# Self-attention scores of a head pair over alternating row halves and four banks

## The edit

The four score banks are S0 to S3. The scores of a pair are issued together: for each query half, the even head's matmul (rows 0 to 63) and then the odd head's (rows 64 to 127), each into the bank of its head. Two pairs are in flight. Transposes use bank T0 and attend bank O0; the second names for T and O, which only work outside the self-attention heads uses, become S2 and S3. The loop goes over pairs, and the order on TensorE, VectorE and ScalarE is moved to match.

```diff
--- before.py
+++ after.py
@@ -693,7 +693,8 @@
         gl, m = sb("gl", [P, B, FC, S]), sb("m", [P, B, FC, S])
         y = sb("y", [P, B, S])
 
-        bS, bT, bO = ([bank(f"{n}{i}") for i in range(2)] for n in "STO")
+        bS = [bank(f"S{i}") for i in range(4)]
+        bT, bO = [bank("T0"), bS[2]], [bank("O0"), bS[3]]
         bR, bW = bank("R"), bank("W")
 
         ca_in, ff_in, stored = sem("ca_in"), sem("ff_in"), sem("stored")
@@ -813,38 +814,46 @@
                                             start=True, stop=True)
                 last.then_inc(proj_done, 1)
 
-            def scores(h):
-                b, p2, lo = h // HEADS, h % HEADS // 2, h % 2 * DH
-                if h >= 2:
-
-                    pe.wait_ge(exp_done, h - 1)
-                if h % HEADS == 0:
+            def scores(J):
+
+                b, p2 = J // PAIRS, J % PAIRS
+                if J == 1:
+
+                    pe.wait_ge(ln_done, 1)
+                if J >= 2:
+
+                    pe.wait_ge(exp_done, 2 * J - 2)
+                if p2 == 0:
                     pe.wait_ge(q_evac, b * 4 + 4)
                     pe.wait_ge(kv_evac, b * 8 + 8)
                 for t in range(QT):
-                    last = nc.tensor.matmul(bS[h % 2][:, t * S:(t + 1) * S], q[lo:lo + DH, b % 2, p2, t * P:(t + 1) * P],
-                                            k[lo:lo + DH, b % 2, p2, :], start=True, stop=True)
-                last.then_inc(s_done, 1)
+                    for e in range(2):
+                        lo = e * DH
+                        last = nc.tensor.matmul(bS[(2 * J + e) % 4][:, t * S:(t + 1) * S],
+                                                q[lo:lo + DH, b % 2, p2, t * P:(t + 1) * P],
+                                                k[lo:lo + DH, b % 2, p2, :], start=True, stop=True)
+                        if t == QT - 1:
+                            last.then_inc(s_done, 1)
 
             def transposes(h):
-                if h >= 2:
-                    pe.wait_ge(t_evac, h - 1)
+                if h >= 1:
+                    pe.wait_ge(t_evac, h)
                 pe.wait_ge(norm_done, h + 1)
                 for kt in range(QT):
                     for t in range(QT):
-                        last = nc.tensor.transpose(bT[h % 2][:, kt * S + t * P:kt * S + (t + 1) * P],
+                        last = nc.tensor.transpose(bT[0][:, kt * S + t * P:kt * S + (t + 1) * P],
                                                    pr[:, h % RINGP, t, kt * P:(kt + 1) * P], eye[:])
                 last.then_inc(t_done, 1)
 
             def attend(J):
                 b, p2 = J // PAIRS, J % PAIRS
-                if J >= 2:
-                    pe.wait_ge(o_evac, J - 1)
+                if J >= 1:
+                    pe.wait_ge(o_evac, J)
                 pe.wait_ge(t_evac, 2 * J + 2)
                 for kt in range(QT):
                     for e in range(2):
                         h = 2 * p2 + e
-                        last = nc.tensor.matmul(bO[J % 2][e * DH:(e + 1) * DH, 0:S], v[:, b % 2, kt, h * DH:(h + 1) * DH],
+                        last = nc.tensor.matmul(bO[0][e * DH:(e + 1) * DH, 0:S], v[:, b % 2, kt, h * DH:(h + 1) * DH],
                                                 prT[:, h % RINGP, kt, :], start=(kt == 0), stop=(kt == QT - 1))
                 last.then_inc(av_done, 1)
 
@@ -974,17 +983,8 @@
                     mean(0, 1)
                 if n == 6:
                     variance(0, 1)
-            scores(0)
-            scores(1)
-            for h in range(NH2):
-                if h < NQKV:
-                    project(1, h)
-                if h + 2 < NH2:
-                    scores(h + 2)
-                if h >= 4 and h % 2 == 0:
-                    attend(h // 2 - 2)
-                if h >= 1:
-                    transposes(h - 1)
+            def beside(h):
+
                 if h == HEADS:
 
                     pe.wait_ge(ca_in, 16 * len(load[0]))
@@ -1009,8 +1009,22 @@
                 if h == HEADS + 13:
                     pe.wait_ge(ctx_act, 4)
                     context_g(1)
-            attend(NJ - 2)
-            transposes(NH2 - 1)
+
+            scores(0)
+            scores(1)
+            for J in range(NJ):
+                if J < NQKV // 2:
+                    project(1, 2 * J)
+                transposes(2 * J)
+                beside(2 * J)
+                if J + 2 < NJ:
+                    scores(J + 2)
+                if J < NQKV // 2:
+                    project(1, 2 * J + 1)
+                transposes(2 * J + 1)
+                if J >= 1:
+                    attend(J - 1)
+                beside(2 * J + 1)
             cscores(0)
             cscores(1)
             attend(NJ - 1)
@@ -1087,14 +1101,14 @@
                 if h >= RINGP:
                     act.wait_ge(t_done, h - RINGP + 1)
                 for t in range(QT):
-                    last = nc.scalar.activation(pr[:, h % RINGP, t, :], bS[h % 2][:, t * S:(t + 1) * S], ACT.Exp,
+                    last = nc.scalar.activation(pr[:, h % RINGP, t, :], bS[h % 4][:, t * S:(t + 1) * S], ACT.Exp,
                                                 bias=nmax[:, h % HEADS, t:t + 1],
                                                 accum_out=rsum[:, t, h % HEADS:h % HEADS + 1])
                 last.then_inc(exp_done, 1)
 
             def heads_out(J):
                 act.wait_ge(av_done, J + 1)
-                nc.scalar.activation(oT[:, J // PAIRS % 2, J % PAIRS, :], bO[J % 2][:, 0:S], ACT.Copy).then_inc(o_evac, 1)
+                nc.scalar.activation(oT[:, J // PAIRS % 2, J % PAIRS, :], bO[0][:, 0:S], ACT.Copy).then_inc(o_evac, 1)
 
             def keys_out(part):
                 act.wait_ge(ctx_done, part + 1)
@@ -1143,8 +1157,8 @@
                 probabilities(h)
                 if h < 4:
                     q_out(1, h)
-                if h >= 5 and h % 2 == 1:
-                    heads_out((h - 5) // 2)
+                if h >= 4 and h % 2 == 0:
+                    heads_out((h - 4) // 2)
                 if h == HEADS:
                     keys_out(0)
                     keys_out(1)
@@ -1220,7 +1234,7 @@
 
             def maximum(h):
                 dve.wait_ge(s_done, h + 1)
-                nc.vector.tensor_reduce(nmax[:, h % HEADS, :], bS[h % 2][:].rearrange("p (t s) -> p t s", s=S), axis=AX.X,
+                nc.vector.tensor_reduce(nmax[:, h % HEADS, :], bS[h % 4][:].rearrange("p (t s) -> p t s", s=S), axis=AX.X,
                                         op=ALU.max, negate=True).then_inc(max_done, 1)
 
             def inverse(h):
@@ -1232,7 +1246,7 @@
                 dve.wait_ge(t_done, h + 1)
                 if h >= RINGP:
                     dve.wait_ge(av_done, h // 2 - 1)
-                nc.vector.tensor_copy(prT[:, h % RINGP].rearrange("p a s -> p (a s)"), bT[h % 2][:]).then_inc(t_evac, 1)
+                nc.vector.tensor_copy(prT[:, h % RINGP].rearrange("p a s -> p (a s)"), bT[0][:]).then_inc(t_evac, 1)
 
             def residual(b, done, count, bias, added):
 
@@ -1288,14 +1302,15 @@
                 if n == 3:
                     scale_shift(0, 1)
             maximum(0)
+            maximum(1)
             for h in range(NH2):
-                if h + 1 < NH2:
-                    maximum(h + 1)
+                if h + 2 < NH2:
+                    maximum(h + 2)
+                inverse(h)
+                if h >= 1:
+                    probs_out(h - 1)
                 if 4 <= h < NQKV:
                     kv_out(1, h - 4)
-                if h >= 2:
-                    probs_out(h - 2)
-                inverse(h)
                 if h == HEADS + 3:
                     values_out(0)
                     values_out(1)
@@ -1305,7 +1320,6 @@
                     centre(1, 0)
                 if h == HEADS + 11:
                     scale_shift(1, 0)
-            probs_out(NH2 - 2)
             probs_out(NH2 - 1)
             subtract_max(0)
             subtract_max(1)
```

## What the kernel has to compute

```python
def _attn(xq, xc, Wq, Wk, Wv, Wo, bo):
    q = (xq @ Wq).reshape(B, N, HEADS, D_HEAD)      # HEADS = 16, D_HEAD = 64
    k = (xc @ Wk).reshape(B, S, HEADS, D_HEAD)
    v = (xc @ Wv).reshape(B, S, HEADS, D_HEAD)
    scores = jnp.einsum('bnhd,bshd->bhns', q, k) * D_HEAD ** (-0.5)
    attn = jax.nn.softmax(scores, axis=-1)
    out = jnp.einsum('bhns,bshd->bnhd', attn, v).reshape(B, N, HEADS * D_HEAD)
    return out @ Wo + bo
x = _attn(_ln(x, g1, b1), _ln(x, g1, b1), Wq1, Wk1, Wv1, Wo1, bo1) + x
```

## Where the time went without the edit

| before | |
|---|---|
| median of 3 runs (lowest, highest) | 537.16 us (533.91, 537.16) |
| the profiled execution, its own time | 536.65 us |
| its span on the slowest core | 534.9 us |
| spans of the eight cores | 529.2 to 534.9 us |
| TensorE busy, 389 to 482 us | 90.12 of 93.00 us |
| VectorE, ScalarE, GpSimd busy there | 52.18, 42.36, 33.51 us |
| granted clock of TensorE, 389 to 482 us | 0.96 |
| the same, 440 to 450 us | 0.66 |
| scores, mean of one matmul instruction | 0.408 us, 128 of them |
| transposes of one head, span | 0.66 us |
| attend of one pair, span | 1.08 us, 8 instructions |
| VectorE maximum, transpose copy, reciprocal | 0.685, 0.683, 0.156 us |
| ScalarE exponential, each of two per head | 0.473 us, and 0.204 us to read the sum |
| ScalarE eviction of an attend | 0.387 us |

### Profiler output for the unedited kernel

The page is one execution under the profiler, slowest core; times in us unless marked ns, Lnnn a source line. Parts: engine busy times, 40 slices in busy tenths (PEclk is TensorE's granted clock), DMA queues, the critical chain, the costliest instruction groups (busy, mean ns, idle before and its releaser), DMA issues. The chain is left out here.

```text
span 534.9 us, 5934 instructions; the slowest of 8 cores (529.2 to 534.9 us)
## 1 busy us (share of the span) xinstructions
PE 444.0 (83%) x2062; PEld 288.5 (54%) x2062; DVE 407.6 (76%) x426; ACT 306.7 (57%) x648; POOL 259.9 (49%) x184
## 2 busy tenths in 40 slices
PE   2749789988699899698998897386989989999887
PEld 1426455555465455355565565264656557665565
DVE  1029799998979999989899999997446654567644
ACT  4487368568368668657857858620354443363434
POOL 0115367757647757656666656655033332342120
PEclk9958799999799999989999999989999997999989
DMA  7920000000000000000000000000500000000000
GB/s 183 313 77 2 0 0 2 0 1 1 0 2 0 1 0 2 0 1 1 0 1 0 0 1 1 1 1 0 197 0 1 0 2 0 1 1 0 1 1 21
DMA packets 5542, 10.93 MB, mean 20 GB/s; under 512 B 900, under 2 KB 3176, under 8 KB 5416
## 3 DMA queue, kind: packets, MB, share of 16 engines
q1 hardware_dynamic: 5512, 10.54, 6.4%
HBM read 10.28 MB, written 0.26 MB: 20 GB/s over the span
## 5 line engine op out<-in xcount | busy, mean ns | idle before, releaser
L190 POOL TENSOR_TENSOR hs<-hs,Cb 128x960 f32<-128x960 f32 (+1 forms) x96 | 182.4, 1904 | 122.7 <-DVE hs L401 122.7
L401 DVE TENSOR_TENSOR_SCAN hs<-dA,psB 128x960 f32<-128x960 f32 x96 | 184.9, 1926 | 2.1
L549 PE MATMUL psY<-hs,eye 128*128 128x320 f32 (+1 forms) x512 | 150.3, 432 | 5.9 <-POOL hs L190 5.9
L305 ACT ACTIVATE dA<-dt,A 128x319 f32<-128x319 f32 x256 | 120.5, 548 | 5.8 <-DVE hs L401 5.7
L549 PEld LDWEIGHTS psY<-hs,eye 128*128 128x128 f32 x512 | 95.6, 196 | 40.6 <-POOL hs L190 9.1
L391 DVE TENSOR_TENSOR psB<-psB,dtu 128x960 f32<-128x960 f32 x96 | 99.0, 1031 | 20.4 <-PE psB L520 20.2
L520 PE MATMUL psB<-part,sel 96*128 96x320 bf16 (+2 forms) x336 | 54.2, 281 | 43.9 <-DVE hs L401 41.1
L520 PEld LDWEIGHTS psB<-part,sel 96*128 96x128 bf16 x336 | 30.5, 101 | 76.5 <-DVE hs L401 59.4
L754 POOL TENSOR_TENSOR pr<-pr,rinv 128x512 f32<-128x512 f32 x32 | 33.5, 1047 | 72.4 <-DVE rinv L1229 72.4
L291 ACT ACTIVATE Cb<-psP 128x960 f32<-128x960 f32 (+3 forms) x48 | 40.4, 841 | 22.5 <-PE psP L520 22.5
L1090 ACT ACTIVATE pr<-at_S,nmax 128x256 f32<-128x256 f32 x64 | 29.7, 473 | 26.4 <-DVE nmax L1223 26.4
(11 more groups left out here) (160 smaller groups left out, 531.3 us busy)
## 6 DMA issues: line engine op xcount, KB each, us to landing
cw<-in_cw SPq DMA_DIRECT2D x4, 512.0 KB, 9.0
ip<-in_ip SPq DMA_DIRECT2D x4, 256.0 KB, 8.0
wq<-in_wq SPq DMA_DIRECT2D x2, 512.0 KB, 8.4
wo<-in_wo SPq DMA_DIRECT2D x2, 512.0 KB, 11.3
sel<-in_sel SPq DMA_DIRECT2D x1, 768.0 KB, 7.4
Wop<-in_op SPq DMA_DIRECT2D x4, 128.0 KB
wk<-in_wk SPq DMA_DIRECT2D x1, 512.0 KB, 9.8
wv<-in_wv SPq DMA_DIRECT2D x1, 512.0 KB, 10.9
```

The costliest lines, as they stand in the source:

```text
L190: nc.gpsimd.tensor_tensor(hs[:, (U * NP + i) % HRING, 0:n, t0:], hs[:, (U * NP + i) % HRING, 0:n, t0:], Cb[:, U % 2, n0:n0 + n, t0:], ALU. ...
L305: last = nc.scalar.activation(dA[:, i % RING, m, 1:T], dt[:, U % 2, h, 1:T], ACT.Exp, scale=A[:, a:a + 1])
L401: nc.vector.tensor_tensor_scan(hs[:, (U * NP + i) % HRING, 0:n].rearrange("p n t -> p (n t)"), dA[:, i % RING, 0:n].rearrange("p n t -> p ...
L549: last = nc.tensor.matmul(psY[h][:, t0:T], eye[:], hs[:, (U * NP + i) % HRING, m, t0:], start=(n0 + m == 0), stop=(n0 + m == NS - 1))
```

## On the chip

Slower: a run takes 0.6% more time than it did.

| | before | after |
|---|---|---|
| median of all executions | 537.16 us | 540.01 us |
| ratio to before, 95% interval | | 1.006, 1.0042 to 1.0077 |
| span of the profiled execution | 534.9 us | 538.9 us |
| TensorE busy in it | 444.0 us | 430.9 us |

The kernel is slower by 0.6%, although TensorE has 13.1 us less to do. In all comparisons some disturbed executions are left out, so the ratios given are not quotients of the medians, and a difference in us beside a ratio is worked out from the ratio.

What follows compares the result with a forecast made beforehand. TensorE, busy nearly all the time in the self-attention heads, was taken to bound the kernel. Gains of 8.0 us (ten plain pairs) and 4.2 us (six projecting pairs), less 1.5 us filling, sum to 10.7 us: 526.5 us, range 519.5 to 533.0.

Steps and rivals of the forecast that it cites:

- Scores of a pair in 1.06 us: Self-attention scores on TensorE: row halves run at the same time, 1.06 us per pair instead of 2.12, 17.0 us over 16 pairs.
- Projecting pairs at 5.3 us: Pairs during the second sequence's projection: value and key evictions join the loop, about 5.3 us; 0.7 for six pairs, 4.2 us.
- 1.5 us given back for filling at the start: Start of the heads: first transposes wait for the first softmax with nothing beside them, a loss of 1.5 us.
- Plain pairs at 3.5 us: Pairs after the projections: a 3.45 us loop between transposes two heads apart sets about 3.5 us per pair, instead of 4.30.
- A gain of 0.8 for ten pairs: Pairs after the projections: each gains 0.8 us, 8.0 us over ten pairs.
- The way to the other side: Single transpose and attend banks: TensorE waits, idles, its clock falls; pairs stay at 4.3 us, the rest loses 2, 539 us.

## Looking back

### Why the prediction was wrong

The forecast was 526.5 us (519.5 to 533.0), a gain of 10.7 us; the kernel took 540.01 us, 0.6% more than before (ratio 1.006, 1.0042 to 1.0077).

**The main cause.** The change moved TensorE's order, and the side steps, which belong to the LayerNorm and the cross-attention, came to be issued one head's transposes later than before. ScalarE works its instructions off in the order of its queue and kept its share of them at the old place: ahead of the exponentials that TensorE needs next. Before, the transposes of one more head lay between and covered the wait. So in the last eight heads such steps made a chain through all engines. These heads took 23.83 us on the slowest core instead of 15.35 us. On a core that kept the full clock they took 21.56 us, so 6.2 us are the order and the rest is the lower clock that seven of the eight cores had in or right behind that stretch (0.68 from 472 to 488 us on the slowest). With nothing but these steps put one head later, on ScalarE and one on VectorE, the eight heads took 15.91 us, the clock stayed at 1.00 there, and the kernel took 529.79 us, a ratio of 0.9853 to the kernel before (0.9838 to 0.9869). That move alone takes off about 11 us and turns the loss into a gain. Which of the five steps costs how much was not measured.

**Scores of a pair in 1.06 us: right.** They took 1.14 us, and TensorE's busy time for scores fell by 17.7 us (35.6 to 17.9), where 17.0 were forecast. The forecast took this from one loop that already used both row halves, and that reading held. With both heads on the same half, a pair's scores took 1.99 us and the kernel 564.0 us, so within the new order the row halves are worth about 22.5 us of time, clock included. The Trainium skill, page "TensorEngine Tiling (Array Packing)", section "Key Properties", says that different tiles of the array can load weights and multiply in parallel. These two times agree: 1.99 / 1.14 = 1.75, where the table "Theoretical Speedup" of the same page has "Up to 2×".

**Projecting pairs at 5.3 us: right.** They took 5.41 us, 0.62 us less than before.

**1.5 us given back for filling at the start: not seen.** The transposes of head 4 came 15.83 us behind the first scores, before the change 17.18 us. Until the transposes of head 16 the change gained 6.2 us; the forecast's terms up to there (six projecting pairs, two plain ones, the filling) add up to 4.3.

**Plain pairs at 3.5 us: the loop was mis-sized.** They took 3.76 us and more. The forecast closed its loop over transposes, copy, maximum, reciprocal and normalise, 3.45 us. The one that binds goes over the scores: transposes 0.56 until the scores start, scores 1.14, the maximum of the new scores 0.68, the reciprocal queued behind it 0.15, normalise 1.04, together 3.57 us, and hand-overs. With the eviction of attends one head later the pairs still took 3.75 us; when the reciprocal was put ahead of the maximum as well, 3.25 us, and the kernel was 1.2% faster than with the later eviction alone.

**"A gain of 0.8 for ten pairs": the step that failed.** It treated all ten pairs behind the projections as plain ones. Only three are: the other seven carry side steps, and the forecast did not compare the place of each side step in TensorE's new order with its place in ScalarE's. For the last eight of these pairs it counted a gain of 6.4 us. Counted at the full clock, from head 16 to head 24 the change lost 1.5 us, from head 24 to head 31 another 6.2 us and behind them 1.2 us. On the slowest core this reads as a gain of 7.9 us until head 24 (3.2 us of it only because that core of the kernel before had a low clock, 0.66 from 440 to 450 us), then +8.5 us and +2.7 us. Nor would the gain have come with the side steps in place: with them one head later, heads 16 to 31 took 38.7 us, the kernel before 38.2 us at the full clock. With the eviction later and the reciprocal first as well they took 34.9 us.

**The way to the other side** was named in the forecast as idling for single banks, then a lower clock, 539 us. The time was near by luck; the cause was another. One bank each for transposes and attends, put alone into the kernel before, costs 0.39% (0.21 to 0.56), about 2.1 us, and 3.8 us in the median of the cores; in the changed order the single banks remained when the side steps were moved, and the loss was gone. The lower clock did come, after waits for ScalarE's queue.

**An explanation that fell first.** ScalarE idled 38.3 us in front of the evictions of attends. Moving these one head later cut that to 24.7 us and left the time alone (ratio 1.0063 to before, against 1.006 of the change). The idle time moved to the side steps behind them in the queue, whose waits rose from 4.8 to 19.2 us.

**What stays open.** The later steps, the later eviction and the reciprocal first, together, gave 522.71 us. Neither the later eviction nor the reciprocal first was run with the side steps alone, so the share of each in that is not known. The split of the 22.5 us of the row halves between work and clock was not measured either, and no run shows why one core kept the clock that seven lost.

### What to carry to other kernels

When the order on one engine is changed, write down for every instruction that another engine waits for where it now stands, and move the waiting instruction by as much: side steps at the wrong places of in-order queues cost about 11 us here, more than all that faster scores had gained until then. Follow single items (a head) through both timelines and take differences by stretch, on a core that had the same clock in both; totals of idle time pointed at an innocent eviction, and the time of the slowest core mixed the order with the clock. A saving on the bounding engine is to be sized against the next loop with every queued neighbour in it, and by stretch, since only plain rounds run at the plain pace.

### What was not expected of the hardware

The two row halves ran together also when the instructions did not alternate: four on rows 0 to 63 followed by four on rows 64 to 127 took 1.14 us, as eight alternating ones did; eight on the same half took 1.99 us. In the run with four and four, matmuls of the odd head started ahead of ones of the even head that stood before them in the queue: the even head's last, the fourth in the queue, started at 412.82 us, 0.01 us ahead of the eighth and behind all the others. In the runs made, it was enough that the two heads' scores stand next to each other in the queue and use different rows.

Saving TensorE work did not protect its clock. The changed kernel had 13.1 us less work, and on the slowest core its granted clock averaged 0.68 from 472 to 488 us, after idle gaps of 1.44, 1.49 and 2.92 us; with the side steps one head later and no gap above 1.2 us in the last eight heads, it was 1.00 on all cores. Gaps alone do not decide it: in the same execution core 7 idled twice for 2.92 us and kept 1.00, and in the kernel before all cores idled for 1.60 us in front of the same scores, after which two lost the clock and six did not.
